# The node stages of a four-layer graph network: norms from block statistics shared by two engines, gain and bias in the transposed copies, residuals in the evictions

### Which function is being tuned?

```python
def _layernorm(x, axis=-1, eps=1e-05):
    m = jnp.mean(x, axis=axis, keepdims=True)
    v = jnp.var(x, axis=axis, keepdims=True)
    return (x - m) / jnp.sqrt(v + eps)

# layer 0: attention over edge features, out1 with relu, out2
return node_features + update
# layer 1: global token, norm with gain and bias, sum over neighbours
X = X + (g @ Wg_in_w + Wg_in_b)[batch_idx]
Xn = layernorm(X, ln1_g, ln1_b)
msg = (Xn @ msg_w + msg_b)[dst]
agg = jax.ops.segment_sum(msg, src, num_segments=n)
X = X + jax.nn.relu(((1.0 + eps) * Xn + agg) @ lin_w + lin_b)
Xn = layernorm(X, ln2_g, ln2_b)
...
X = X + jax.ops.segment_sum(vmsg, src, num_segments=n)
Xn = layernorm(X, ln3_g, ln3_b)
return X + jax.nn.relu(Xn @ ffn_w1 + ffn_b1) @ ffn_w2 + ffn_b2
# layer 2: two matrices over every edge, sum, then
updated = node_states + jax.nn.relu(agg @ Wn + bn)
return _layer_norm(updated, gamma, beta)
# layer 3: mean over neighbours, three times
h = jax.nn.relu(_sage_conv(x, src, dst, w1_self, w1_neigh, b1))
h = _batch_norm(h, bn1_g, bn1_b)
h_res = h
h = jax.nn.relu(_sage_conv(h, src, dst, w2_self, w2_neigh, b2))
h = h + h_res
h = _batch_norm(h, bn2_g, bn2_b)
h = _sage_conv(h, src, dst, w3_self, w3_neigh, b3)
return _layer_norm(h, ln_g, ln_b)
# after each of the four layers
x = _layernorm(x + layer(x), axis=-1)
```

### Which lines change?

Nine norms take mean and variance from `bn_stats` of every block instead of four passes, and the scaling of 25 blocks is split, 14 on VectorE and 11 on ScalarE. The gain and bias of three norms of layer 1 are applied by ScalarE as it copies the transposed chunk out of PSUM. Residual additions are put into evictions (`bias` as a whole tensor) or behind them, chunk by chunk (`into`), or ahead of the first one (`early`). The batch norm splits its sums between VectorE and TensorE, and ScalarE squares. The stages `slots_stage`, one `far_ends_stage`, `keep1`, `res3` are gone; the first two run beside `shares0` and the product `ev`, on SyncE and GpSimd. In the diff, runs of removed lines that the kernel above shows are cut.

```diff
...
@@ -41,6 +41,8 @@
 BIG = 2.0 ** 100
 LEAST = -2.0 ** 90
 NCH = 4
+NORM_CUT = 14
+SUM_CUT = 12
 WARM_UP = 48
...
@@ -253,6 +252,9 @@
...
+    k.gains = k.sb("gains", [P, 8])
+    for n, s in enumerate(("ln1_g", "ln1_b", "ln2_g", "ln2_b", "ln3_g", "ln3_b")):
+        loads.append((k.gains[:, n:n + 1], a["L1_gnn_" + s].unsqueeze(1)))
...
@@ -1613,15 +1602,15 @@
                 rounds(dve, body)
-def product_stage(k, name, terms, out, width, bias, relu=False, across=()):
+def product_stage(k, name, terms, out, width, bias, relu=False, across=(), gain=None, into=None, early=None, behind=None):
     nc = k.nc
     T = len(terms)
     stride = P if width <= P else 2 * P
     chunks = [(c, min(NCH, NB - c)) for c in range(0, NB, NCH)]
-    turned, turned_in, made, written, clipped = (k.sem(f"{name}_{s}") for s in (
-        "turned", "turned_in", "made", "written", "clipped"))
+    turned, turned_in, made, written, clipped, step = (k.sem(f"{name}_{s}") for s in (
+        "turned", "turned_in", "made", "written", "clipped", "step"))
     with ExitStack() as c:
         xt = k.sb(f"{name}_xt", [P, 2, T, NCH * P], F32, c)
         pt = k.ps(f"{name}_pt", [P, 2, T, 512], c)
@@ -1667,7 +1656,11 @@
                     act.wait_ge(turned, j + 1)
                     if j >= 2:
                         act.wait_ge(made, j - 1)
-                    nc.scalar.copy(xt[0:K, j % 2, :, 0:m * P], pt[0:K, j % 2, :, 0:m * P]).then_inc(turned_in, 1)
+                    if gain is None:
+                        ins = nc.scalar.copy(xt[0:K, j % 2, :, 0:m * P], pt[0:K, j % 2, :, 0:m * P])
+                    else:
+                        ins = act.activation(xt[0:K, j % 2, :, 0:m * P], pt[0:K, j % 2, :, 0:m * P], ACT.Identity, bias=gain[1], scale=gain[0])
+                    ins.then_inc(turned_in, 1)
                     if relu and j >= 1:
                         clip(j - 1)
                 if relu:
@@ -1675,19 +1668,41 @@
             @block.vector
             def _(dve):
+                if early is not None:
+                    early(Chain(dve, step), dve)
+                def add_into(j):
+                    b, m = chunks[j]
+                    if relu:
+                        dve.wait_ge(clipped, j + 1)
+                    else:
+                        dve.wait_ge(written, j + 1)
+                    dve.tensor_tensor(into[:, b:b + m, 0:width], into[:, b:b + m, 0:width], out[:, b:b + m, 0:width], ALU.add)
                 for j, (b, m) in enumerate(chunks):
                     dve.wait_ge(made, j + 1)
+                    rows = bias[:, b:b + m, 0:width] if len(bias.shape) == 3 else over_blocks(bias[:, 0:width], [P, m, width])
                     dve.tensor_tensor(out[:, b:b + m, 0:width],
                                       po[:, j % 2, 0:m * stride].rearrange("p (b f) -> p b f", b=m)[:, :, 0:width],
-                                      over_blocks(bias[:, 0:width], [P, m, width]), ALU.add).then_inc(written, 1)
+                                      rows, ALU.add).then_inc(written, 1)
+                    if into is not None and j >= 1:
+                        add_into(j - 1)
+                if into is not None:
+                    add_into(len(chunks) - 1)
+            if behind is not None:
+                @block.gpsimd
+                def _(pool):
+                    behind(pool)
 class Chain:
-    def __init__(self, dve, step, variances=None, roots=None):
+    def __init__(self, dve, step, variances=None, roots=None, scaled=None, shared=None):
         self.dve, self.step, self.n = dve, step, 0
         self.variances, self.roots, self.rooted = variances, roots, 0
+        self.scaled, self.shared, self.normed = scaled, shared, 0
     def root(self, ins, place):
@@ -1701,16 +1716,26 @@
         ins.then_inc(self.step, 1)
         self.dve.wait_ge(self.step, self.n)
-    def norm(self, k, out, x, sq, col, gain=None, bias=None, eps=1e-5):
+    def norm(self, k, out, x, gain=None, bias=None, eps=1e-5):
         dve, full = self.dve, [P, NB, D]
...
+        stats, mean, rstd, apart = k.stats, k.col[:, 0, :], k.col[:, 1, :], k.col[:, 2, :]
+        for b in range(NB):
+            ins = dve.bn_stats(stats[:, b, :], x[:, b, :])
+        self(ins)
+        dve.tensor_tensor(mean, stats[:, :, 1], stats[:, :, 4], ALU.add)
+        dve.tensor_tensor(rstd, stats[:, :, 2], stats[:, :, 5], ALU.add)
+        self(dve.tensor_tensor(apart, stats[:, :, 1], stats[:, :, 4], ALU.subtract))
+        self(dve.scalar_tensor_tensor(apart, apart, 0.25, apart, ALU.mult, ALU.mult))
+        self(dve.scalar_tensor_tensor(rstd, rstd, 1.0 / D, apart, ALU.mult, ALU.add))
+        self.root(dve.tensor_scalar(rstd, rstd, eps, None, ALU.add), rstd)
+        self.normed += 1
+        dve.scalar_tensor_tensor(mean, mean, -0.5, rstd, ALU.mult, ALU.mult).then_inc(self.scaled, 1)
+        dve.wait_ge(self.scaled, self.normed)
+        for b in range(NORM_CUT):
+            ins = dve.tensor_scalar(out[:, b, :], x[:, b, :], k.col[:, 1, b:b + 1], k.col[:, 0, b:b + 1], ALU.mult, ALU.add)
+        self(ins)
+        dve.wait_ge(self.shared, self.normed)
         if gain is not None:
             self(dve.tensor_tensor(out[:], out[:], over_blocks(gain[:], full), ALU.mult))
             self(dve.tensor_tensor(out[:], out[:], over_blocks(bias[:], full), ALU.add))
@@ -1723,17 +1748,28 @@
         act.activation(ap, ap, ACT.Sqrt).then_inc(roots, 1)
...
+def node_stage(k, name, program, norms=(), load=None):
+    step, variances, roots, scaled, shared = (k.sem(f"{name}_{s}") for s in ("step", "variances", "roots", "scaled", "shared"))
     with k.block() as block:
         @block.scalar
         def _(act):
-            root_program(act, variances, roots, [k.col[:, 1, :] for _ in range(norms)])
+            for n, (out, x) in enumerate(norms):
+                act.wait_ge(variances, n + 1)
+                act.activation(k.col[:, 1, :], k.col[:, 1, :], ACT.Sqrt).then_inc(roots, 1)
+                act.wait_ge(scaled, n + 1)
+                for b in range(NORM_CUT, NB):
+                    ins = act.activation(out[:, b, :], x[:, b, :], ACT.Identity, bias=k.col[:, 0, b:b + 1], scale=k.col[:, 1, b:b + 1])
+                ins.then_inc(shared, 1)
         @block.vector
         def _(dve):
-            program(Chain(dve, step, variances, roots), dve)
+            program(Chain(dve, step, variances, roots, scaled, shared), dve)
+        if load is not None:
+            @block.sync
+            def _(sp):
+                load(sp)
 def store_stage(k, name, pairs):
@@ -1765,6 +1801,11 @@
                 pe.wait_ge(summed, 2)
                 pe.matmul(pr[:, 0:D], g[:].to_broadcast([P, P]), k.w["Wg"][:], start=True, stop=True).then_inc(spread, 1)
+            @block.scalar
+            def _(act):
+                act.wait_ge(step, 1)
+                act.copy(kept[:], k.X[:]).then_inc(copied, 1)
             @block.vector
             def _(dve):
                 link = Chain(dve, step)
@@ -1774,40 +1815,52 @@
                 dve.tensor_scalar(g[:], pg[:, 0:1], 1.0 / N, k.gtok[:], ALU.mult, ALU.add).then_inc(summed, 1)
                 dve.wait_ge(spread, 1)
                 link(dve.tensor_tensor(row[:], pr[:, 0:D], k.r["Wg"][:], ALU.add))
+                dve.wait_ge(copied, 1)
                 link(dve.tensor_tensor(k.X[:], k.X[:], over_blocks(row[:], [P, NB, D]), ALU.add))
 def batch_norm_stage(k, name, x, sq, gain, bias):
     nc, full = k.nc, [P, NB, D]
-    step, summed, spread, variances, roots = (k.sem(f"{name}_{s}") for s in (
-        "step", "summed", "spread", "variances", "roots"))
+    step, summed, spread, centred, squared, variances, roots = (k.sem(f"{name}_{s}") for s in (
+        "step", "summed", "spread", "centred", "squared", "variances", "roots"))
+    parts = [(b, min(5, NB - 1 - b)) for b in range(0, NB - 1, 5)]
     with ExitStack() as c:
-        part = k.sb(name + "_part", [P, 2, D], F32, c)
+        part = k.sb(name + "_part", [P, D], F32, c)
         row = k.sb(name + "_row", [P, 2, D], F32, c)
         pr = k.ps(name + "_pr", [P, 2, 512], c)
         with k.block() as block:
             @block.tensor
             def _(pe):
...
+                pe.wait_ge(step, 1)
+                for b in range(SUM_CUT, NB):
+                    pe.matmul(pr[:, 0, 0:D], k.ones[:], x[:, b, :], start=(b == SUM_CUT), stop=False)
+                pe.wait_ge(summed, 1)
+                pe.matmul(pr[:, 0, 0:D], k.ones[:], part[:], start=False, stop=True).then_inc(spread, 1)
+                for n, (b, m) in enumerate(parts):
+                    pe.wait_ge(squared, n + 1 if n < len(parts) - 1 else n + 2)
+                    for q in range(b, b + m + (n == len(parts) - 1)):
+                        mm = pe.matmul(pr[:, 1, 0:D], k.ones[:], sq[:, q, :], start=(q == 0), stop=(q == NB - 1))
+                mm.then_inc(spread, 1)
             @block.scalar
             def _(act):
+                for n, (b, m) in enumerate(parts):
```

(107 more changed lines are left out.)

21 lines of the change are left out of this document (removed), and 3 rows, old and new, of the table rows.

### What did one profiled run look like?

How to read it: one execution, slowest core, us unless ns; L and a number is a source line. 1 busy time by engine, 2 the same in 40 slices (tenths; PEclk the granted TensorE clock), 3 DMA queues, 4 the chain that set the end, 5 groups by cost and what they waited for, 6 DMA issues and landing times. The chain is left out here.

```text
span 5978.7 us, 108483 instructions
## 1 busy us (share of the span) xinstructions
PE 4054.4 (68%) x27840; PEld 3339.3 (56%) x27841; DVE 3606.1 (60%) x11532; ACT 1572.5 (26%) x4579; POOL 3146.9 (53%) x3236
## 2 busy tenths in 40 slices
PE   4333333299987556538577777764899999949775
PEld 3222222299963444434466666664788888835333
DVE  7444444388886888866677777775544444450123
ACT  2000000299950356620111111111233333310000
POOL 1777777677426773000277777750677777710000
PEclk9955555599976555559788888876999999979888
DMA  7121111322200245517122222240223233336643
GB/s 226 53 54 54 52 54 52 67 54 52 52 26 15 78 120 146 159 41 264 54 77 76 77 77 77 77 61 11 73 77 77 76 77 77 76 43 246 241 177 141
DMA packets 597905, 536.15 MB, mean 90 GB/s; under 512 B 315474, under 2 KB 531278, under 8 KB 584990
## 3 DMA queue, kind: packets, MB, share of 16 engines
q1 hardware_dynamic: 481182, 370.32, 20.6%
q0 software_dynamic: 116608, 164.52, 10.8%
HBM read 389.07 MB, written 145.43 MB: 89 GB/s over the span
## 5 line engine op out<-in xcount | busy, mean ns | idle before, releaser
L1283 POOL DMA_INDIRECT es_rows<-table_kv,es_far x832 | 813.6, 978 | 876.2 <-ACT es_far L1277 648.0
L1283 POOL DMA_INDIRECT ms_rows<-table_a,ms_far x832 | 812.6, 977 | 457.4 <-ACT ms_far L1277 235.4
L275 POOL DMA_INDIRECT rows_by_dst<-rk_rows,at x782 | 757.5, 969 | 351.1 <-issue 237.8
L275 POOL DMA_INDIRECT ids_by_src<-src_meta,at x782 | 760.6, 973 | 279.2 <-issue 246.3
L440 PE MATMUL rk_po<-rk_rhs,rk_oht 128*128 128x200 f32 x400 | 203.1, 615 | 619.2 <-DVE rk_m L592 619.2
L881 PE MATMUL ct_slots<-ct_src_hot,ct_dst_hot 128*128 128x128 bf16 x1408 | 366.6, 285 | 283.3 <-issue 160.6
L440 PEld LDWEIGHTS rk_po<-rk_rhs,rk_oht 128*128 128x128 f32 x400 | 102.5, 317 | 642.0 <-DVE rk_m L592 524.0
L1040 PE MATMUL es_sums<-es_rows,es_woh 128*128 128x193 f32 x1664 | 425.3, 412 | 0.0
L1601 DVE TENSOR_SCALAR ms_oht<-ms_nodes,iota_col 128x512 bf16<-128x512 f32 x208 | 156.1, 751 | 380.1 <-PE ms_nodes L1047 378.3
L608 DVE TENSOR_TENSOR rk_weighed<-rk_rows,att_m 128x512 f32<-128x512 f32 x100 | 69.8, 698 | 520.1 <-DMA rk_rows<-in_edge_attr 520.1
L853 DVE TENSOR_SCALAR ct_src_hot<-iota_h,ct_src_key 128x128 bf16<-128x128 bf16 x1408 | 363.3, 263 | 32.2 <-PE ct_slots L883 22.1
(11 more groups left out here) (463 smaller groups left out, 10285.3 us busy)
## 6 DMA issues: line engine op xcount, KB each, us to landing
sg_gs_rows<-count_src SPq DMA_DIRECT2D x75, 1600.0 KB, 6.2
count_src<-ct_out SPq DMA_DIRECT2D x625, 64.0 KB
gs_rows<-count_dst SPq DMA_DIRECT2D x25, 1600.0 KB, 6.1
count_dst<-ct_out SPq DMA_DIRECT2D x312, 128.0 KB
rows_by_dst<-blank_row SPq DMA_DIRECT2D x1, 28288.0 KB
at_rows<-rows_by_dst SPq DMA_DIRECT2D x208, 136.0 KB
ms_feat<-rows_by_dst SPq DMA_DIRECT2D x208, 128.0 KB
rk_rows<-in_edge_attr SPq DMA_DIRECT2D x390, 64.0 KB
```

Source lines behind the costliest of these rows:

```text
L275: pool.indirect_dma_start(table, bass.IndirectOffsetOnAxis(ap=at[0:lanes, place:place + 1], axis=0), rows[0:lanes], None).then_inc(sent, 16)
L1283: pool.indirect_dma_start(rows[:, s, g, 0:table.shape[1]], None, table, bass.IndirectOffsetOnAxis(ap=far[:, s, g:g + 1], axis=0)).then_inc ...
```

### What were the times without the change?

| | before |
|---|---|
| median of 3 runs | 5983.52 us |
| profiled execution | 5980.49 us, span 5978.7 us |
| TensorE matmul busy | 4054.4 us (68%) |
| VectorE busy | 3606.1 us (60%) |
| ScalarE busy | 1572.5 us (26%) |
| GpSimd busy | 3146.9 us (53%) |
| granted TensorE clock, mean | 0.785 |

### What was predicted before the run?

VectorE's full passes over 128x3200 tensors in node stages between barriers were taken to bound what could be saved; terms 72 + 21 + 22 + 8.5 + 14 + 14 were given as 153 us, predicting 5833 us, range 5802 to 5862.

### Did it help?

Faster: a run takes 2.3% less time than it did.

The changed kernel takes 5845.49 us (median of 4 runs, 5837.62 to 5852.61), the kernel before 5983.83 us beside it (4 runs): 138.3 us less, ratio 0.9767 (95% interval 0.9745 to 0.9789). The prediction was 5833 us, 151 less. The profiled executions have spans of 5978.7 and 5845.6 us, 133.1 apart.

What follows compares the result with a forecast made beforehand.

Steps and rivals of the forecast that it cites:

- nine norms: Node stages: each norm falls from 18.6 us to about 10.7, so 8 saved, nine times: 72 us.
- The claim that the stages are closed by barriers: Node stages: VectorE alone works through 128x3200 tensors, so nearly every pass removed there comes off the end.
- gain and bias of three norms: Three norms also lose gain and bias, two passes each: 21 us saved.
- residuals and 1 + eps, keep1 and res3: Residual passes and eps scaling save 26 us, 4 comes back; removed stages keep1 and res3 save 4 and 4.5.
- two batch norms: Strided sums of 5.50 us halved or turned into matmuls, square moved to ScalarE, overlapped: 7 us each, 14.
- slot load: Load and conversions, 2565.9 to 2581.1 with 13.02 us idle, go behind the shares and ev product: 14 us saved.
- the statistics: In each norm: 25 statistics of one block, about 0.2 to 0.27 us apiece, so 5 to 6.7 us.
- short operations: In each norm: short operations and root take about 2 us.
- the scaling: In each norm: split 14 to 11, 2.8 to 4.3 us; ScalarE at up to 0.39 an operation may be longer.
- all such costs together: Residuals: 4 us comes back, from ffn1's early passes outlasting the first eviction's 4 to 5 us wait, and last adds.
- The strongest rival: Heavy stages: shorter pauses lower TensorE's clock, paying back more than 153 us over 4054 of matmul: about 6000; slower 0.02.

### Why was the prediction right, and by how much its terms were off?

The direction and the size were right: 151 us of saving were forecast and 138.3 measured (5983.83 to 5845.49, ratio 0.9767 with an interval of 0.9745 to 0.9789, so 126 to 153 us), within the range. The main cause of the measured outcome is the nine norms, just under half of it. With the old norm alone put back the kernel took 5908.2 us, by its ratio to the kernel before (0.9877) 66 us more than changed, with 17 either way; in its trace each norm was 18.6 us again where the changed kernel has 11.3, and these differences add up to 65.8 us.

The claim that the stages are closed by barriers and so every pass that VectorE drops comes off the end held. With gain and bias of three norms again as passes of 3.5 us each, and one pass for 1 + eps, the kernel took 5866.61 us, by its ratio (0.9806) 23 more, and 23.7 us arose in its trace at the places of these passes.

| term | forecast, us | found, us | from |
|---|---|---|---|
| nine norms | 72 | 66 | old norm put back |
| gain and bias of three norms | 21 | 21 | passes put back, trace |
| residuals and 1 + eps, keep1 and res3 | 30.5 | 26.8 | passes put back, trace (25.4), and 1.4 for 1 + eps from the traces before and after |
| two batch norms | 14 | 16.7 | traces before and after; 15.4 when put back; 12 with the longest second one seen |
| slot load | 14 | 7.3 to 7.8 | stages put back, trace |
| sum | 151.5 | about 138 | measured 138.3 |

The forecast called its sum 153; its terms make 151.5, as in the table. That the found terms meet the measured time so closely is in part luck: most of them are read from one trace each, and the measured saving itself is known only to 13 us either way.

**The norms, step by step.** The forecast took 5 to 6.7 us for the statistics, about 2 for short operations and 2.8 to 4.3 for the scaling, 10.7 in all. The statistics came out at the low end, 4.93 us for 25 blocks, or 0.197 each, just what one more block of 128 columns added to an eviction. The scaling came out at the high end: ScalarE's eleven blocks take 4.34 us and it was the longer side. So a norm saves 7.3 us and not 8. Its parts are shown: with all 25 blocks scaled on VectorE a norm takes 13.4 us, so the statistics bring 5.2, net of 3 us that the scaling block by block costs there (6.49 for 25 blocks in place of 3.49 in one pass), and the second engine 2.1. The Trainium skill, ScalarE: Activation LUTs (What ACT_TABLE_LOAD costs), states that an ACTIVATE takes 186 ns and 0.833 ns an element, 93 ns more for each pointer operand, and that neighbours overlap by 93. With two pointers and 128 elements that is an estimate of 386 ns a block, and the trace agrees: 4.34 us for eleven is 395. For one copy of 512 columns out of PSUM the same figures give an estimate of 0.61 us plain and 0.80 with two pointers; the traces have 0.58 and 0.76, a little less, with nearly the same difference. The root is followed at once by ScalarE's Identity with no more than 0.60 us of idle time, the time in which VectorE makes the reciprocal; the same page (Table sets: the hidden batching unit) has the cheap functions in every table set, and the trace agrees.

**The slot load was the worst-sized term.** The forecast read the whole gap of 15.2 us between the last comparison of the counts stage and the shares, with 13.02 us of idle time, as the slot load's. With the load and its conversions moved away, 7.5 us of it stayed: the counts stage does not end before its last stores, which the queue of SyncE still issues until about 2564 us, 5 us behind VectorE's last comparison. The trace before shows it as well: the last store was issued at 2571.07 us, 5.2 behind that comparison, and the slot load only at 2573.73. With the two stages put back alone the gap was 14.8 us, 7.3 more. The step that failed is that an idle stretch was ascribed to what stands behind it, when a part of it was the end of the stage before.

**Residuals.** The whole passes went, but early work costs what it lasts beyond the first wait. Two passes of 3.49 us ahead of ffn1's first eviction left the norm stage at the end of layer 1 with 3.3 us of saving out of 7; the forecast had allowed 4 for all such costs together. And the removed stages gave 2.9 and 3.8 us, where 4 and 4.5 were forecast. The copy took 1.83 us in the trace before and the barrier with it 0.9, which makes 2.7 and not 4. The other stage took 4.4 us there (3.49 and 0.93), as forecast; 0.6 of it was not saved, which fits that its addition now stands chunk by chunk behind the evictions of the product ahead of it.

**Batch norms.** 7 us each were forecast, 7.5 and 9.2 found. What the forecast did not see is that their end is now set by TensorE, and so by its clock: VectorE waits 5.33 us in the first and 3.70 in the second for 25 matmuls that take 7.47 and 5.85 us. In the second the granted clock was 1.00 throughout, the full 2.4 GHz, and in the first it was 0.77 on average, so for part of the sum at 1.2 GHz; TensorE had paused for 2.01 us before either sum. The length of the pause just ahead does not decide it: ahead of the second batch norm's first sum TensorE paused for 3.1 us in the changed kernel, in the one with all scaling on VectorE and in the one with the slot stages put back, and this sum took 3.17, 4.65 and 5.92 us; with the residual passes put back the pause was 6.93 us and the sum took 5.30. The second batch norm took 20.6 us in the changed kernel and 23.9, 25.2 and 24.4 in the other three, none of which changes that stage. So the 9.2 us are the best case of what was seen, the worst is 4.6, and what lowers the clock in one execution and not in another stays open. The Trainium skill, TensorE: Matmul & The Clock Gate (Part 1: The HAM clock gate), describes a gate that passes four or all of eight clock pulses, by how busy the array has been of late. The traces agree with two such levels, as the sum that takes 3.17 us at a granted clock of 1.00 takes 5.92 at 0.50; by what activity the gate turns, no run here shows.

**The other side.** The strongest rival was that shorter pauses would lower TensorE's clock in the heavy stages. It did not occur: the mean granted clock was 0.785 before and 0.786 after, and from the end of the first batch norm to the first eviction of the dense sum behind it passed 139.6 us in the trace before and 139.5 after. Kernels with means from 0.79 to 0.858 took times that their passes explain; in the one with the highest mean the clock differs most in the third to the eighth of the 40 slices (0.9 and not 0.5), where TensorE is busy for two to three tenths only.

**What the two profiles differ by and the change does not.** The spans differ by 133 us, 5 less than the sum. The untouched edge sum took 7.6 us longer after (1073.7 against 1066.1), the message stage 3 longer, and all that precedes the node stages 7.1 us less. The edge sum took from 1064.5 to 1073.7 us in kernels that all have it unchanged, and the last comparison ahead of the node stages ended between 2558.6 and 2564.9 us in seven kernels that agree up to there, at 2565.9 before; so most of this is from run to run.

### What carries over to other kernels?

Where one engine walks over whole tensors between barriers, count passes: one sweep of 25 block statistics (4.93 us) replaced two reductions, a subtraction and a square (14 us), and was worth more than twice what sharing the scaling with a second engine was (5.2 against 2.1 us a norm). Before an idle stretch is booked to the transfer behind it, look in the queue of the engine that closes the stage before, for what still drains there. Work put ahead of a stage's first eviction is free only as long as the pipeline's first wait, some 4 to 5 us here.

### What did the runs show of the hardware?

- A statistics instruction on 128x128 float32 follows another in 0.197 us, a scaling by two pointers on VectorE in 0.26 (3.68 us for 14), on ScalarE in 0.395 (4.34 us for 11).
- Two conversions and a copy of 128x832 float32, every second element read, take 0.92 us each on GpSimd, where VectorE takes 0.59.
- The same 25 float32 matmuls take 5.85 or 7.47 us in one and the same execution, at a granted clock of 1.00 or 0.77. The same 13, behind the same pause of 3.1 us, take 3.17, 4.65 or 5.92 us in three kernels that agree in them.
- The mean granted clock of an execution (0.785 to 0.858) says little about its time here: the kernel with the highest mean, all scaling on VectorE, took 5857.23 us, longer than the changed kernel at 0.786.
